# Bank reads of the second quantised product, the eighth row block, the gate's waits and the order of the last chunk

### Which function is being tuned?

```
def _layernorm(x, eps=1e-5): ...
# layer 0: attention with q = k = v, plus a feed-forward with quantised operands
xn = _layernorm(x)
q  = xn @ wq.T + bq                       # seen as 16 heads of 64
attn = softmax(q_h @ q_h.T / 32) @ q_h ;  a = attn @ wu.T + bu
h  = bitlinear(xn, w1, b1); h = gelu(h) ; f = bitlinear(h, w2, b2)
     # bitlinear: rmsnorm, quantise activations per token to 8 bits, weights to {-1,0,1}
x = x + a + f
# layer 1: RWKV block plus a ternary product
xn = _layernorm(x); xn_ = layernorm(xn) ; xp = shift by one token
k, v, r = (mix of xn_, xp) @ Wk, Wv, Wr
wkv = scan over tokens: a = ew*a + exp(k)*v ; b = ew*b + exp(k) ; a / (b + 1e-8)
y = xn + (sigmoid(r) * wkv) @ Wo                       # the output product
yn = layernorm(y)
gate = sigmoid(yn @ Wfr)
kk = square(relu((0.5*yn + 0.5*shift(yn)) @ Wfk))
rwkv = y + gate * (kk @ Wfv)
x = x + rwkv + (quantised xn) @ ternary.T + bias
```

### What does the change do?

The second quantised product's two banks of the first column half are read by VectorE at point 7 ahead of its other work there, and the statistics follow at point 8 (`f2_evac` becomes `f2_banks` and `f2_stats`); quantised blocks 6 and 7 of the second half move from points 8 and 9 to 10 and 11. The first two units of the output product do seven of their eight row blocks before the wait for the eighth. The gate's first unit of each half waits for its two banks one by one. The reciprocal of row block 0 (`inv`) moves from point 40 to 41. In the last chunk alone: all eight quantised blocks of the second half move to points 8 to 15; the sums over the hidden layer and the spread of the factors stand earlier in the output projection; the third key/value/receptance product comes earlier and in another order; the second half's transposes move from point 34 to 35.

```diff
@@ -189,7 +189,9 @@
 
     XN_AT = {(0, 3): 0, (1, 0): 1, (1, 1): 2, (1, 2): 3}
     HEAD_AT = {2: [0], 4: [1], 6: [2], 7: [3, 4], 8: [5, 6], 106: [7], 108: [8], 110: [9], 112: [10]}
-    QUANT_AT = {**{u: u for u in range(6)}, 8: 6, 9: 7}
+    QUANT_AT = {**{u: u for u in range(6)}, 10: 6, 11: 7}
+    QUANT_LAST = {8 + g: g for g in range(8)}
+    LAST = NCH - 1
     LN_AT = {6 + 2 * k: k for k in range(8)}
     PEAK_AT = {82 + 2 * k: k for k in range(8)}
     RANGE_AT, XQ_AT, S_MADE_AT = 97, 104, 114
@@ -455,7 +457,7 @@
                 s_bc(c + 1)
             if 20 <= u <= 23:
                 l1_tr(c, 0, u - 20)
-            if u == 34:
+            if u == (34 if c < LAST else 35):
                 for k in range(2):
                     l1_tr(c, 1, k)
             if u in (44, 46):
@@ -511,12 +513,15 @@
                         i = e.matmul(ps[:], aT[:, t, k, :], ring[w % RING][:, k * 512:(k + 1) * 512],
                                      start=(k == 0), stop=(k == 7))
                     done["u", c, hf, t] = mark(i)
-                    if (hf, t) == (0, 2):
+                    if (hf, t) == (0, 2 if c < LAST else 1):
                         h_tr(c)
                     if c + 1 < NCH and (hf, t) in XN_AT:
                         xn_tr(c + 1, XN_AT[hf, t])
+                    if (hf, t) == (1, 2) and c == LAST:
+                        f_bc(c)
                 freed[w] = n["m"]
-            f_bc(c)
+            if c < LAST:
+                f_bc(c)
             if c + 1 < NCH:
                 q_proj(c + 1)
 
@@ -572,27 +577,36 @@
                 if hi == 512:
                     done["kvr", c, q] = mark(ins)
 
-            for q in range(2):
+            for q in range(2 if c < LAST else 3):
                 take_bank(("kvr", c, q))
                 e.wait_ge(s_mix, 6 * c + 1 + q)
                 kvr(q, 0, 256)
             after(c, 36)
             e.wait_ge(s_mix, 6 * c + 4)
             kvr(0, 256, 512)
-            take_bank(("kvr", c, 3))
-            kvr(3, 0, 512)
-            after(c, 37)
+            if c < LAST:
+                take_bank(("kvr", c, 3))
+                kvr(3, 0, 512)
+                after(c, 37)
             e.wait_ge(s_mix, 6 * c + 5)
             kvr(1, 256, 512)
-            wk.append(weights(KVR + 1))
-            take_bank(("kvr", c, 4))
-            kvr(4, 0, 512)
-            after(c, 38)
-            after(c, 39)
-            take_bank(("kvr", c, 2))
+            if c < LAST:
+                wk.append(weights(KVR + 1))
+                take_bank(("kvr", c, 4))
+                kvr(4, 0, 512)
+                after(c, 38)
+                after(c, 39)
+                take_bank(("kvr", c, 2))
             e.wait_ge(s_mix, 6 * c + 6)
-            kvr(2, 0, 512)
+            kvr(2, 0 if c < LAST else 256, 512)
+            if c == LAST:
+                take_bank(("kvr", c, 3))
+                kvr(3, 0, 512)
             freed[wk[0]] = n["m"]
+            if c == LAST:
+                wk.append(weights(KVR + 1))
+                take_bank(("kvr", c, 4))
+                kvr(4, 0, 512)
             for q in range(5, 24):
                 if q % 4 == 0:
                     wk.append(weights(KVR + q // 4))
@@ -606,17 +620,26 @@
             tern(1, [weights(TN)], 0, 2, 60)
 
             w = [weights(WO), weights(WO + 1)]
-            for un in range(8):
-                p, hf, i = un // 4, (un // 2) % 2, un % 2
-                t = 2 * p + i
-                ps = take_bank(("wo", c, un))
-                if un == 0:
-                    e.wait_ge(s_rw, 8 * (c + 1))
-                for k in range(8):
+            def wo(un, ks):
+                hf, t = (un // 2) % 2, 2 * (un // 4) + un % 2
+                ps = Dps[bank["wo", c, un] % 4]
+                for k in ks:
                     ins = e.matmul(ps[:], rwT[:, k * 512 + t * 128:k * 512 + t * 128 + 128],
                                    ring[w[hf] % RING][:, k * 512:(k + 1) * 512],
-                                   start=(k == 0), stop=(k == 7))
-                done["wo", c, un] = mark(ins)
+                                   start=(k == 0), stop=(k == 7), skip_group_check=True)
+                return ins
+
+            for un in range(8):
+                hf = (un // 2) % 2
+                if un != 1:
+                    take_bank(("wo", c, un))
+                if un == 0:
+                    e.wait_ge(s_rw, 8 * c + 7)
+                    take_bank(("wo", c, 1))
+                    wo(0, range(7))
+                    wo(1, range(7))
+                    e.wait_ge(s_rw, 8 * (c + 1))
+                done["wo", c, un] = mark(wo(un, range(7 if un < 2 else 0, 8)))
                 if un in (5, 7):
                     freed[w[hf]] = n["m"]
                 after(c, 62 + un)
@@ -627,11 +650,10 @@
                 p, hf, i = un // 4, (un // 2) % 2, un % 2
                 t = 2 * p + i
                 ps = take_bank(("fr", c, un))
-                if un % 4 == 0:
-                    for q in range(2):
-                        k = bank["yh", c, p, q]
-                        e.wait_ge(s_bank[k % 4], k // 4 + 1)
                 for k in range(8):
+                    if un % 4 == 0 and k % 4 == 0:
+                        kb = bank["yh", c, p, k // 4]
+                        e.wait_ge(s_bank[kb % 4], kb // 4 + 1)
                     ins = e.matmul(ps[:], yn[:, k, 2 + t * 128:2 + t * 128 + 128],
                                    ring[w[hf] % RING][:, k * 512:(k + 1) * 512],
                                    start=(k == 0), stop=(k == 7))
@@ -807,8 +829,10 @@
                 yh(c, 1, 1)
             if 37 <= u <= 63 and (u - 36) % 3 == 1:
                 oc = (u - 36) // 3 - 1
-                if 0 <= oc < 8:
+                if 0 < oc < 8:
                     inv(c, oc)
+            if u == 41:
+                inv(c, 0)
             for s in sched(c, u):
                 step(c + 1, s)
 
@@ -867,7 +891,7 @@
                 after(c, u)
             for s in sched(c, 36):
                 step(c + 1, s)
-            for q in [0, 3, 2] + list(range(5, 24)):
+            for q in ([0, 3, 2] if c < LAST else [0, 2, 3]) + list(range(5, 24)):
                 oc, m = q // 3, q % 3
                 k = bank["kvr", c, q]
                 if m == 0:
@@ -1150,7 +1174,7 @@
             e.tensor_scalar(hqT[p][:, 1024 * g:1024 * g + 1024], slot(2 * (g % 2), 2), ROUND, -ROUND,
                             ALU.add, ALU.add).then_inc(s_hq, 1)
 
-        def f2_evac(c, p, hf):
+        def f2_banks(c, p, hf):
 
             for i in range(2):
                 t = 2 * p + i
@@ -1158,6 +1182,9 @@
                 xs = xA[c % 2][:, t * D + hf * 512:t * D + hf * 512 + 512]
                 e.scalar_tensor_tensor(xs, Dps[d][:], pl[:, 44 + t:45 + t], xs, ALU.mult,
                                        ALU.add).then_inc(s_bank[d], 1)
+
+        def f2_stats(c, p, hf):
+
             for i in range(2):
                 k = bank["f2", c, p, 2 * hf + i]
                 e.wait_ge(s_bank[k % 4], k // 4 + 1)
@@ -1221,7 +1248,7 @@
                 own(e.tensor_copy(xcar[:].rearrange("q (k o) -> q k o", o=1), xln[:, :, 513:514]))
             join()
             mix(p, xk, CMK)
-            if p:
+            if p and c < LAST:
                 tern_evac(c, 0, 3)
             mix(p, xv, CMV)
             mix(p, xr, CMR)
@@ -1339,8 +1366,11 @@
                             ALU.add).then_inc(s_fin, 1)
 
         def after(c, u):
-            if u in QUANT_AT:
-                g = QUANT_AT[u]
+            quant = QUANT_AT if c < LAST else QUANT_LAST
+            if u == 7:
+                f2_banks(c, 0, 0)
+            if u in quant:
+                g = quant[u]
                 if g % 2 == 0:
                     h_scaled(c, 1, g)
                     h_scaled(c, 1, g + 1)
@@ -1358,8 +1388,11 @@
                     xq16(c + 1, 1)
                 if u == S_MADE_AT:
                     s_evac(c + 1)
-            if u in (7, 15, 23, 31):
-                f2_evac(c, u // 16, u // 8 % 2)
+            if u == 8:
+                f2_stats(c, 0, 0)
+            if u in (15, 23, 31):
+                f2_banks(c, u // 16, u // 8 % 2)
+                f2_stats(c, u // 16, u // 8 % 2)
             if u == 18:
                 xq2(c, 0, 0)
                 xq2(c, 0, 1)
@@ -1502,12 +1535,15 @@
                     if hf and t % 2 == 0 and c + 1 < NCH:
                         for t2 in (t, t + 1):
                             xn_evac(c + 1, t2)
-                    if (hf, t) == (0, 3):
+                    if (hf, t) == (0, 3 if c < LAST else 2):
                         h_stats(c)
+                    if (hf, t) == (1, 3) and c == LAST:
+                        f_evac(c)
                     d = d_wait(("u", c, hf, t))
                     xs = xA[c % 2][:, t * D + hf * 512:t * D + hf * 512 + 512]
                     e.tensor_tensor(xs, Dps[d][:], xs, ALU.add).then_inc(s_bank[d], 1)
-            f_evac(c)
+            if c < LAST:
```

(3 more changed lines are left out.)

### What does the profiler show before the change?

One profiled execution on the slowest core, in us unless ns is written; L12 is line 12 of the kernel. 1 busy time (PEld: TensorE's weight loads), 2 busy tenths in 40 slices (PEclk: granted clock), 3 DMA queues, 4 the chain that ended last, 5 costly groups with the idle time before them and its releaser, 6 DMA issues.

```text
span 3832.1 us, 80643 instructions; the slowest of 8 cores (3821.3 to 3832.1 us)
## 1 busy us (share of the span) xinstructions
PE 3550.9 (93%) x26492; PEld 1741.8 (45%) x26492; DVE 2218.0 (58%) x3417; ACT 2311.6 (60%) x5481; POOL 996.6 (26%) x1174
## 2 busy tenths in 40 slices
PE   5956797999999999999999999999999999999898
PEld 3423443445444454445444454445444454444343
DVE  5576564446753667537653667538664567537752
ACT  4954266754787547855687547855687547854130
POOL 2114222142203502043213412034112512034212
PEclk8557898999999999999999999999999999999999
DMA  9689869663335433363334533363334524353445
GB/s 270 180 232 177 153 155 172 149 222 108 132 123 183 160 127 118 121 226 105 132 123 161 187 111 122 128 212 124 131 118 145 202 96 138 126 199 105 143 146 201
DMA packets 98559, 590.38 MB, mean 154 GB/s; under 512 B 11120, under 2 KB 11120, under 8 KB 47984
## 3 DMA queue, kind: packets, MB, share of 16 engines
q1 hardware_dynamic: 79632, 499.22, 38.9%
q0 software_dynamic: 18528, 86.00, 11.0%
HBM read 593.56 MB, written 58.72 MB: 170 GB/s over the span
## 4 chain that ended last, share of the span: by engine, by line
PE 77%; DVE 8%; DMA 7%; issue 4%; ACT 3%; POOL 1%; DVEq 0%; ACTq 0%; SPq 0%; POOLq 0%
PE ps L665 12%; PE ps L648 12%; PE ps L496 11%; PE ps L533 10%; PE ps L298 6%; PE ps L315 6%; PE ps L568 5%; PE ps L355 3%; PE ps L616 3%; PE ps L511 3%; PE ps L635 2%; PE ps L281 2%; DMA w<-tmp 2%; DMA ring<-wb 2%; ACT E L730 1%
## 5 line engine op out<-in xcount | busy, mean ns | idle before, releaser
L730 ACT ACTIVATE E<-ps,mcols 128x512 bf16<-128x512 f32 x2048 | 1377.9, 685 | 470.3 <-PE ps L315 455.9
L533 PE MATMUL ps<-ring,H 128*128 128x512 fp8e4 x2048 | 484.0, 390 | 30.1 <-DMA ring<-w 16.3
L496 PE MATMUL ps<-xqT,ring 128*128 128x512 bf16 x2048 | 456.2, 384 | 28.3 <-DVE tmp L1089 13.8
L648 PE MATMUL ps<-H,ring 128*128 128x512 bf16 x2048 | 464.0, 379 | 0.0
L665 PE MATMUL ps<-ring,H 128*128 128x512 bf16 x2048 | 460.5, 379 | 0.0
L298 PE MATMUL ps<-qpk 64*128 64x512 bf16 x2048 | 404.7, 406 | 24.6 <-DVE V L1053 15.2
L730 ACT ACTIVATION_READ_ACCUMULATOR E<-ps,mcols 128x1 f32 x2048 | 415.2, 203 | 0.0
L315 PEld LDWEIGHTS ps<-V,E 128*128 128x128 bf16 x8192 | 291.2, 101 | 253.5 <-issue 251.8
L315 PE MATMUL ps<-V,E 128*128 128x64 bf16 x8192 | 363.0, 199 | 15.8 <-DVE raw L950 14.5
L1642 POOL TENSOR_TENSOR tmp<-tmp 128x512 f32<-128x512 f32 x248 | 315.6, 1273 | 127.0 <-ACT tmp L858 113.9
L1553 DVE TENSOR_TENSOR H<-tmp 128x512 bf16<-128x512 f32 x256 | 176.3, 689 | 284.9 <-ACT tmp L919 284.8
(11 more groups left out here) (207 smaller groups left out, 4566.2 us busy)
## 6 DMA issues: line engine op xcount, KB each, us to landing
ring<-wb SPq DMA_DIRECT2D x334, 1024.0 KB, 5.2
ring<-w SPq DMA_DIRECT2D x192, 512.0 KB, 3.3
wb<-wc POOLq DMA_DIRECT2D x30, 1024.0 KB, 24.0
H<-wl SPq DMA_DIRECT2D x12, 2048.0 KB, 21.3
out<-xA POOLq DMA_DIRECT2D x32, 512.0 KB, 4.7
xA<-x POOLq DMA_DIRECT2D x28, 512.0 KB, 5.6
x<-wl SPq DMA_DIRECT2D x5, 2048.0 KB, 19.1
xA<-wl SPq DMA_DIRECT2D x5, 2048.0 KB, 16.6
```

The source lines that it names most:

```text
L496: i = e.matmul(ps[:], ring8[w % RING][:, k * 512 + j * 128:k * 512 + j * 128 + 128], xqT[:, k * 512:(k + 1) * 512], start=(k == 0), stop=( ...
L533: ins = e.matmul(pss[i][:], hqT[p][:, fb * 256 + i * 128:fb * 256 + i * 128 + 128], ring8[w % RING][:, (fb % 8) * 512:(fb % 8) * 512 + 512 ...
L648: ins = e.matmul(ps[:], ring[w % RING][:, (fb % 4) * 1024 + k * 128: (fb % 4) * 1024 + k * 128 + 128], ymT[:, k * 512:(k + 1) * 512], star ...
L730: e.activation(out=E[:, es + 512 * a:es + 512 * a + 512], in_=Sps[2 * (s % 2) + a][:], func=AF.Exp, scale=1.0 / 32.0, bias=mcols[:, 2 * pr ...
```

### What were the times without the change?

| | us |
|---|---|
| median of 3 runs (3832.52 to 4184.64) | 3833.43 |
| the profiled execution's own time | 3833.73 |
| span of the profiled execution, slowest core | 3832.1 |
| spans of the 8 cores | 3821.3 to 3832.1 |
| granted clock, mean of a core | 0.952 to 0.954 |
| TensorE (PE) busy | 3550.9 |
| VectorE (DVE) busy | 2218.0 |
| ScalarE (ACT) busy | 2311.6 |

### What did the forecast say?

TensorE, busy 93% of the span, was taken to bound the kernel, so only its idle time could be won: 9.4 + 5.3 + 1 + 3 + 6 + 4 = 28.7 us, trimmed to 26 us, giving 3807 us, range 3796 to 3822.

### Faster or slower?

Change in run time: -1.1%.

The changed kernel takes 3789.69 us (median of 4 runs, 3787.94 to 3791.19), 0.9888 of the time before, 95% interval [0.9869, 0.9907]: 43 us faster (three runs before took 3831.80 to 3833.43 us), with 36 to 50 us inside the interval. Where the cores of one die showed a lower granted clock than the others, the run stands in no ratio of this text.

A forecast was written before the change was run, and what follows sets the result against it.

The forecast's parts named there:

- three such waits are touched: TensorE's idle time in all chunks: waits for the last row block (15.4 us), quantised product's banks (9.7 us), gate (1.2 us seen).
- attention work coming late: Strongest opposing case: VectorE held at the earlier bank read delays attention and quantisation, 3 us more a chunk, 3855 us, inside 2%.
- The bank reads: Second quantised product: freeing its banks before the quantisation removes most of 5.3 us outside the last chunk.
- The eighth row block apart: Output product: fourteen matmuls ahead of the wait cover all 9.4 us of the other chunks, about 3 us in the last.
- The gate's waits: Gate: waits by block cover at most about 1 us a chunk, only 1.2 us seen; counted as 1 us.
- The last chunk: Last chunk's terms: 3 us output product, 6 us later quantisation, 4 us earlier sums and reordered keys and values.
- Quantising the second half later: Last chunk: removes waits of 4.4 and 4.0 us, but the next bank read falls 2 to 3 us late; 6 us left.
- The earlier sums: Last chunk: earlier sums of squares, with the reordered keys and values, take perhaps 4 us off the idle ahead of L568.
- The reordered keys and values: Last chunk: with the earlier sums of squares, perhaps 4 us off the idle ahead of L568.
- a VectorE chain that stays: Last chunk: most of the idle ahead of L568 is a VectorE chain the change does not remove.

### Why the kernel got 43 us faster and not 26

**The main cause.** In each chunk but the last the attention of the next one starts inside the second quantised product. Its first scores cannot start until VectorE has copied the transposed values from PSUM, and VectorE works in order. Before, two statistics and a scaled and rounded block pair, 4.3 us, stood between VectorE's reads of the product's banks and the last copies, and TensorE waited 2.4 us in each of chunks 2 to 7. The change moves both behind the copies. With the bank reads it makes the product 4.59 us shorter in each of these chunks, 27.5 us in all. That is most of the 44 us by which the slowest core's trace is shorter, or of the 46.9 us of the cores' mean. Three kernels show it. With only the block pair moved back by two points 19 us are gained (ratio 0.9951 [0.9934, 0.9969]), the product is 3.54 us shorter and TensorE's wait for the copies falls from 15.2 to 0.9 us. With only the copies put ahead of the pair, the pair staying, the product is shorter by the same 3.54 us. With only the bank reads ahead and the statistics behind, 16 us are gained (0.9957 [0.9940, 0.9974]), and 7.8 us of the wait are left. The Trainium skill, "PSUM — Partial Sum Buffer", section "Engine vs sequencer instructions", says that VectorE's queue is strictly first in, first out. The trace agrees: the copies started 0.6 us after the last rounding did, though their transposes had ended 2.6 us earlier (about 1811.2, copies at 1813.78).

**The step that failed** was the first count: "three such waits are touched", those for the eighth row block, for the banks and in the gate. The list of TensorE's waits held a fourth, as large as the largest of them: the scores on the copies of the values (15.2 us), on the line right behind the eighth block's (15.4 us). The diff moves the quantised pair from points 8 and 9 of the program's order to 10 and 11, and the last copies are made at points 7 and 8. The prediction read the moved lines of VectorE only for what they release themselves, and took what stood behind them in the same queue for a risk (attention work coming late) when it was the gain. In the traces that is 16.1 us (6 x 2.68), on which the forecast had nothing.

**A second term was missing**: a wait also cost clock. Behind the 2.4 us wait the next eight matmuls took 2.73 us instead of 1.74 on average. They were slow in 38 of 48 cases, with a mean granted clock of 0.50 to 0.68 over them, and ran at 1.00 in the ten others. With the wait at 1.2 us or less none of 48 was slow. That is 5.9 us more (6 x 0.99). The Trainium skill, "TensorE: Matmul & The Clock Gate", section "A second HAM failure mode: psum-queue depth-cycling", describes frequent short idle times between groups of matmuls, with a clock that goes back and forth between its two levels at a cost in throughput. This trace agrees in kind: idle times of 0.9 and 2.4 us, and the clock down behind them.

**The bank reads** were forecast to give most of 5.3 us in the chunks before the last. The matmuls across them are 1.05 us shorter in each, 6.3 us: right in mechanism and near in size.

**The eighth row block apart** was forecast at 9.4 us in chunks 2 to 7 and 3 us in the last. The stage ahead of the output product is 1.62 us shorter in each, 9.7 us. With this part of the change alone it was 9.6 us there and 2.3 us in the last chunk, where a wait of 4.4 us for the second unit's bank took the place of the 6.0 us for the block. That is right in mechanism, and near in size.

**The gate's waits** by block were put at 1 us. The gate is 0.13 us shorter in chunks 2 to 7 and 0.86 us in the last, 1.6 us; no kernel had this part alone.

**The last chunk** was forecast to give 13 us and gave 6.5. Quantising the second half later was to remove two waits, of 4.4 and 4.0 us, for 6 us net. The 4.4 us wait for the banks became one of 2.1 us at the next bank read, which comes late, as forecast. The 4.0 us wait was misread: it stands ahead of the product's first matmul and is for the first blocks of the first half, and 3.8 us of it are left. The product itself is 4.7 us shorter, some 2.4 us of it clock (an estimate: half of the difference between TensorE's busy time at granted clock 0.50 in it, 8.7 us before and 4.0 us after). The earlier sums brought nothing by themselves: the output projection of attention, where they stand, is 1.0 us longer, with a wait of 1.0 us for GpSimd that the kernel before does not have. The reordered keys and values gave nothing either: with their old order and the rest of the change the last chunk takes 378.45 us, against 378.84. The forecast was perhaps 4 us from these two together, and it held the rest of the idle time there for a VectorE chain that stays. That part is borne out: in the first 50 us of keys and values VectorE is busy 41.5 us. In four stretches of 50 us of the last chunk TensorE had been idle 28 us; the same four, moved 40 us forward, in the kernel after:

```profile
3440.00:3490.00 50.00, 45.23 (x209) 21.08 (x208) 35.48 (x52) 21.00 (x32) 25.68 (x27) 0.94 0.25 85
3490.00:3540.00 50.00, 46.75 (x238) 21.68 (x237) 37.81 (x58) 2.37 (x2) 7.03 (x13) 0.99 0.38 127
3540.00:3590.00 50.00, 41.05 (x208) 20.34 (x207) 42.65 (x84) 10.02 (x14) 10.52 (x22) 0.86 0.48 169
3590.00:3640.00 50.00, 43.10 (x197) 18.67 (x196) 34.42 (x47) 14.76 (x23) 13.41 (x21) 0.97 0.33 110
```

TensorE's idle time in them is 4.8, 3.3, 9.0 and 6.9 us, 24 us where it was 28.

**The sum.** The forecast had 15.7 us for the chunks before the last and 13 us for the last. By the traces, mean of the cores, it is 38.7 us in chunks 2 to 7, 6.5 us in the last, and about 2 us in the first chunk and ahead of it, where one run differs from the next by as much. The last chunk's overcount (6.5 us) hid part of the 22 us that were missed.

### What carries over to other kernels?

When a diff moves work on an engine that runs in order, list what stands behind the moved work in its queue, find each of those in the critical engine's list of waits, and count their waits, not only those on the moved work itself. Where that list holds many short waits, sum it by what released them and account for every line of the size of those that you count. A wait is also read by where it stands: two waits of the same product can be for different blocks, and only one of them moves. Here, with VectorE busy 41.5 of 50 us, reordering what TensorE does with its results gave nothing.

### What did the runs show of the hardware?

- A wait of TensorE of 2.37 us was followed in 38 of 48 cases by a piece in which eight matmuls took up to 3.4 us instead of 1.74, with a mean granted clock of 0.50 to 0.68 over them (1.2 GHz in part or in all); in the ten others it was 1.00. With only the output product changed, and this wait the same, it was 14 of 48. So one and the same wait costs between 2.4 and about 4 us, and changes elsewhere in the kernel alter its price: about 4 us of the 14 us of the kernel with only the eighth block apart came that way. With the wait at 1.2 us and the one of 0.9 us a little ahead of it gone, it was none of 48; with the 0.9 us one left and the longer one gone, none of 48 as well.
- Gains of parts did not add: 3.54 and 3.38 us a chunk alone, 4.59 us together, since each alone already took away the half-clock piece.
